# A third of each attention mask made on GpSimd instead of ScalarE

### What is the reference?

```python
h = relu(layernorm(x))                       # 6144 x 128
H = h @ W.T + b
s, r = H @ a_s, H @ a_r
e = leaky_relu(A * s + A * r.T, 0.2)         # 6144 x 6144
att = softmax(where(A > 0, e, NEG), axis=1)
x = x + att @ H
```

### Which lines change?

For every half from the sixth on, GpSimd writes the first 1024 columns of the mask, by one comparison (is the entry at most 0), and ScalarE writes the other 2048. GpSimd's instruction waits for the half's load, for the mask buffer (the reduction two halves back), and for VectorE's first product of the half before. VectorE's step that reads from PSUM overwrites those 1024 columns, and so waits for the mask of its half.

```diff
--- before.py
+++ after.py
@@ -286,6 +286,7 @@
         relu_ready = sem("relu_ready")
         w_ready = sem("w_ready")
         mask_ready = sem("mask_ready")
+        first_masked = sem("first_masked")
         sums_copied = sem("sums_copied")
         score_vec = Steps(sem("score_vec"), ["product", "from_psum", "leaky"])
         early_vec = Steps(sem("early_vec"), ["product", "leaky"])
@@ -421,6 +422,19 @@
                     row = 64 * c + 32 * part
                     pool.memset(pick[row:row + 1, c, :], 1.0).then_inc(ident_ready, 1)
 
+            def first_columns(n):
+
+                k, c = n // 2, n % 2
+                s = k % SLOTS1
+                pool.wait_ge(half_full[s][c], 16 * len(LOADS[c]) * (k // SLOTS1 + 1))
+                pool.wait_ge(half_max, n - 1)
+                pool.wait_ge(score_vec.sem, score_vec.at(n - 1 - EH, "product"))
+                pool.tensor_scalar(mask[n % 2][:, 0:LW], slot[s][:, c * HALF:c * HALF + LW], 0.0, None,
+                                   ALU.is_le).then_inc(first_masked, 1)
+
+            for n in range(EH + 1, 2 * NT):
+                first_columns(n)
+
 
         @block.scalar
         def _(act):
@@ -547,7 +561,8 @@
                 if not (isinstance(n, int) and n < 2):
                     act.wait_ge(half_max, n - 1)
                 buf = n % 2 if isinstance(n, int) else c
-                act.activation(mask[buf][:], slot[s][:, c * HALF:(c + 1) * HALF], ACT.Relu,
+                a = 0 if isinstance(n, int) and n <= EH else LW
+                act.activation(mask[buf][:, a:], slot[s][:, c * HALF + a:(c + 1) * HALF], ACT.Relu,
                                scale=STEEP, bias=ones[:]).then_inc(mask_ready, 1)
 
             early_masks = [[0], [1], [2, 3]]
@@ -1170,6 +1185,8 @@
                 n = nth(i, s, c)
                 first, rest = (slot[s][:, c * HALF:c * HALF + LW], slot[s][:, c * HALF + LW:(c + 1) * HALF])
                 vec.wait_ge(w_ready, n - EH + 1)
+                if not (isinstance(n, int) and n <= EH):
+                    vec.wait_ge(first_masked, n - EH)
                 vec.scalar_tensor_tensor(first, leaky, s02_col[:, bass.ds(SLOTS1 * i + s, 1)], first,
                                          ALU.add, ALU.mult).then_inc(score_vec.sem, 1)
                 vec.wait_ge(score_vec.sem, score_vec.at(n - EH, "product"))
```

### What did one profiled run look like?

The page is one execution under the profiler, slowest core; times in us unless marked ns, Lnnn a source line. Parts: engine busy times, 40 slices in busy tenths (PEclk is TensorE's granted clock), DMA queues, the critical chain, the costliest instruction groups (busy, mean ns, idle before and its releaser), DMA issues.

```text
span 1651.4 us, 19998 instructions
## 1 busy us (share of the span) xinstructions
PE 1496.9 (91%) x6829; PEld 1074.3 (65%) x6829; DVE 1206.8 (73%) x1725; ACT 1018.8 (62%) x955; POOL 2.1 (0%) x13
## 2 busy tenths in 40 slices
PE   3699999999999999189999999999999999999998
PEld 2355544444455444178878787878788787878787
DVE  5422135444444577899999999999999999999990
ACT  4323100000010212199999999999999999999994
POOL 0000000000000000000000000000000000000000
PEclk9899999999999999589999999999999999999999
DMA  5378698888889986335444444444444544445410
GB/s 200 117 283 286 230 333 303 301 306 309 307 308 350 375 301 216 153 120 176 161 170 167 159 159 159 166 174 175 159 159 162 181 171 160 159 160 174 176 56 11
DMA packets 113322, 338.07 MB, mean 205 GB/s; under 512 B 8576, under 2 KB 57728, under 8 KB 94848
## 3 DMA queue, kind: packets, MB, share of 16 engines
q1 hardware_dynamic: 81792, 312.36, 53.5%
q10 hardware_dynamic: 31488, 25.17, 4.6%
HBM read 321.77 MB, written 15.73 MB: 204 GB/s over the span
## 4 chain that ended last, share of the span: by engine, by line
PE 70%; ACT 12%; issue 9%; DVE 7%; DMA 1%; ACTq 0%; DVEq 0%; SPq 0%
PE psum L710 28%; PE psum L821 24%; PE psum L812 8%; ACT probT L603 6%; ACT mask L550 4%; PE psum L791 2%; PE psum L783 2%; DVE stage L1176 1%; PE psum L687 1%; PE psum L721 1%; ACT feats L454 1%; PE psum L696 1%; PE psum L735 1%; ACT early L593 1%; DVE early L1123 1%
## 5 line engine op out<-in xcount | busy, mean ns | idle before, releaser
L821 PE MATMUL psum<-probT,feats 128*128 128x256 f32 x2304 | 560.6, 386 | 59.2 <-ACT probT L603 59.0
L710 PE MATMUL psum<-ring_mem,gated 128*128 128x512 f32 x1152 | 511.7, 597 | 9.9 <-DMA ring_mem<-in_adj_cols_dram 9.9
L821 PEld LDWEIGHTS psum<-probT,feats 128*128 128x128 f32 x2304 | 415.1, 190 | 132.6 <-ACT probT L603 85.9
L710 PEld LDWEIGHTS psum<-ring_mem,gated 128*128 128x128 f32 x1152 | 218.5, 192 | 261.7 <-issue 249.8
L603 ACT ACTIVATE probT<-psum 128x1024 f32<-128x1024 f32 x288 | 294.0, 1021 | 17.1 <-PE psum L812 17.1
L1185 DVE CUSTOM_DVE_ANT_0 stage<-stage,mask 128x3072 f32<-128x3072 f32 x48 | 161.2, 3359 | 9.1 <-DVE stage L1176 9.1
L1185 DVE CUSTOM_DVE_ANT_0 early<-early,mask 128x3072 f32<-128x3072 f32 x44 | 147.8, 3359 | 8.4 <-DVE early L1176 8.4
L812 PE MATMUL psum<-ident,early 128*128 128x128 f32 x1152 | 151.4, 275 | 1.7 <-ACT early L593 1.7
L812 PE MATMUL psum<-ident,stage 128*128 128x128 f32 x1152 | 149.7, 273 | 1.5 <-ACT stage L593 1.5
L812 PEld LDWEIGHTS psum<-ident,early 128*128 128x128 f32 x1152 | 134.9, 142 | 21.8 <-issue 6.3
L812 PEld LDWEIGHTS psum<-ident,stage 128*128 128x128 f32 x1152 | 133.2, 140 | 20.5 <-issue 3.5
(11 more groups left out here) (123 smaller groups left out, 1116.5 us busy)
## 6 DMA issues: line engine op xcount, KB each, us to landing
ring_mem<-in_adj_cols_dram SPq DMA_DIRECT2D x144, 1024.0 KB, 5.3
early<-in_adj_dram SPq DMA_DIRECT2D x72, 768.0 KB, 5.5
stage<-in_adj_dram SPq DMA_DIRECT2D x72, 768.0 KB, 5.5
early<-in_adj_dram SPq DMA_DIRECT2D x72, 256.0 KB, 3.1
stage<-in_adj_dram SPq DMA_DIRECT2D x72, 256.0 KB, 3.2
scratch<-carry ACTq DMA_DIRECT2D x12, 768.0 KB, 7.9
carry<-scratch ACTq DMA_DIRECT2D x6, 1024.0 KB, 6.0
scratch<-in_x_dram SPq DMA_DIRECT2D x6, 512.0 KB, 4.4
```

Of the source, the lines that this page charges most:

```text
L710: mm = pe.matmul(acc0[g % 3], gated[:, c * CB + j, :], slot0[:, j, :], start=c == 0 and j == 0, stop=c == NC - 1 and j == CB - 1)
L821: mm = pe.matmul(acc1[qs], feats[:, blk, :], probT[v % 2][:, j * 2 * P:(j + 1) * 2 * P], start=blk == 0, stop=blk == NT - 1)
```

### How long did it take before?

| what | before |
|---|---|
| time, median of 3 (lowest to highest) | 1655.62 us (1653.44 to 1656.43) |
| the profiled execution: its own time / span | 1653.15 us / 1651.4 us |
| busy in the span: TensorE, VectorE, ScalarE, GpSimd | 1496.9, 1206.8, 1018.8, 2.1 us |
| the masks in layer 2 (3072 columns each), on ScalarE | 96 of 2.86 us |
| exponentials of a half, on ScalarE | 96 of 2.86 us |
| idle time of ScalarE ahead of the exponentials, for VectorE's row maximum | 11.2 and 6.2 us |
| idle time of VectorE ahead of its mask reduction, for its own leaky step | 9.1 and 8.4 us |

### What was expected?

The prediction took VectorE to set the pace in layer 2's steady part. Its terms summed as 1655.6 - 1 + 7 + 11 = 1673 us; it gave 1672 us, range 1653 to 1698 us.

### What happened to the run time?

New time over old: 1.006, so slower.

The changed kernel takes 1665.11 us (median of six runs, 1662.96 to 1671.74) against 1655.29 us before (six runs): a ratio of 1.006, 95% interval 1.0036 to 1.0084. The loss is about 10 us. The profiled execution took 1664.88 us with a span of 1663.1 us, 11.7 us longer than the span before.

A forecast was written before the change was run, and what follows sets the result against it.

The forecast's parts named there:

- VectorE sets the pace, so ScalarE's saving buys nothing: Steady part of layer 2: about 0.95 us less ScalarE mask work in each of 91 halves gains nothing, as VectorE does not wait for it.
- One microsecond won at the start of layer 2: Start of layer 2, where ScalarE has a backlog: the lighter mask work gains 1 us once.
- 7 us in the 68 halves whose load is in time: Ahead of the leaky step: GpSimd's instruction runs over and holds VectorE about 0.1 us in 68 halves, 7 us.
- 11 us in the 23 halves whose load is late: Gap ahead of the mask reduction: GpSimd starts there and holds it up to 1 us; at half that price, 11 us.
- the case of no loss: Opposite case: the engines do not hold each other up or GpSimd gives way, 1654.5 us; chance within 0.2% 0.32, faster 0.10.
- The clock: Rival from the experiments: lighter ScalarE makes TensorE pause, its clock falls and VectorE pays, time near 1665; no chance given.

### Why was the prediction right, and where its terms were off?

**The cause.** The kernel became 9.8 us slower (1665.11 against 1655.29) because GpSimd's read of the score tile holds VectorE's steps that have two SBUF inputs. It does so only in the halves whose load lands late: the read then begins in the gap between two such steps, or just ahead of one. VectorE's busy time rose by 11.3 us with the same instructions: 16 mask reductions took 3.92 us instead of 3.36 (9.0 us), and five leaky steps were longer by 2.3 us together. With the late halves' masks given back to ScalarE whole, and GpSimd's other 68 instructions kept, the kernel took 1654.52 us against 1655.20 for the kernel before on the same chip, and no step was longer. With GpSimd's comparison added to a ScalarE that made the whole mask, it took 1670.01 us. With a fill that writes the same 1024 columns and reads nothing, in place of the comparison, it took 1655.38 us and no step was longer.

**VectorE sets the pace, so ScalarE's saving buys nothing: right.** Before the change both engines were some 96% busy in the steady stretch, and the busy shares did not tell them apart. What told was the waits there (us in total, times, longest), VectorE's first, all of them, and then ScalarE's for VectorE:

```profile
DVE early L1185 <- DVE early L1176: 6.1, 32, 0.2
DVE stage L1185 <- DVE stage L1176: 5.7, 30, 0.2
DVE early L1164 <- issue: 4.5, 8, 0.6
DVE scratch L1211 <- DVE rinv L1205: 3.1, 15, 0.2
```

```profile
ACT early L593 <- DVE negmax L1197: 8.7, 8, 1.2
ACT stage L593 <- DVE negmax L1197: 3.0, 7, 0.7
```

VectorE never stopped for ScalarE in that stretch, mostly 0.19 us ahead of the mask reduction for its own result, while ScalarE waited for VectorE's row maximum. After the change ScalarE had 74.3 us less to do and waited 59.6 us more for that maximum. With a third of its masks simply left out, and no GpSimd, the kernel took 1654.54 us: the offload is worth nothing within the interval (0.9983 to 1.0016), even for free.

**One microsecond won at the start of layer 2: not seen.** VectorE's stop for TensorE there shrank from 2.46 to 0.44 us, more than was given. But after TensorE's new pauses VectorE waited for it elsewhere, 1.0 and 0.9 us in the steady stretch, and over the layer its waits for TensorE ahead of the step that reads from PSUM came to 2.6 us against 2.7. A gain of this size is also below what the measured times can tell.

**7 us in the 68 halves whose load is in time: this step failed.** It put GpSimd's instruction at 0.9 to 1.2 us, from the fills in the profile, and let all of it hold VectorE, 0.1 us too long for the room ahead of the leaky step. Measured, these halves cost nothing. The comparison is reported for 2.77 us, far more, but only a part at its start holds VectorE: where a leaky step was caught, its 2.28 us began 0.91 us after GpSimd's start. In the ordinary halves it begins 0.93 us after, and is free. In the kernel with the added comparison GpSimd started 0.07 us later, and the leaky step was 0.03 us longer. Two errors nearly cancelled here, a reported duration taken too short and a hold taken as the whole of it: 2.77 us held in full would be, as an estimate, 1.84 us for each of these halves, over 120 us in all. That this term was off by no more than 7 us was luck.

**11 us in the 23 halves whose load is late: right in mechanism, and in size in part by luck.** The sum priced each at half of 1 us; the half was a choice, read from no row. It was 22 halves: 16 at 0.56 us, five at 0.1 to 0.7 us, one free, 11.3 us together. That GpSimd gets its turn in the gap ahead of the reduction is what the trace shows in the 16. Released inside the leaky step it makes almost no way until that step ends (it ends 2.62 to 2.64 us after it, whenever it was released, and takes 2.77 us undisturbed), takes the 0.19 us gap, and the reduction waits for the rest, 0.56 us. The five were not foreseen: there the load landed just ahead of the leaky step, GpSimd was first, and the leaky step was the one held.

The sum was 1673 us and the value given 1672; 1665.11 was measured, 7 us under the value, the size of the term that failed. The range given, 1653 to 1698 us, also took in the case of no loss, so that the time fell into it says little; what bears the forecast out is the longer VectorE steps in the late halves.

The Trainium skill, "SBUF — State Buffer", section "Who interferes with whom", says that a VectorE instruction with two SBUF inputs contends with a GpSimd instruction that reads SBUF and not with one that only writes it. The trace agrees on both sides: 3.92 against 3.36 us with the comparison, 3.36 us with the fill. It says too that a VectorE instruction with at most one SBUF input, outside the modes that use two ports, does not contend. The trace agrees: the step that reads from PSUM took its 1.27 or 1.28 us, as before the change, in all 75 halves in which a comparison ran beside it. The same page has the pair of SBUF ports that the two engines share locked for the whole instruction. There page and measurement differ, and the measurement decides: of 2.77 reported microseconds some 0.9 held VectorE, and for 1.84 us of them a step with two SBUF inputs ran undelayed. How much of the 2.77 us GpSimd spends at work, and how much the profile adds, was not taken apart.

**The clock was not the cause.** It fell to 0.83 in some stretches of 20 us of the changed kernel, after a pause of TensorE of 3.14 us. Over the steady stretch it was 0.97 there and 1.00 before. It fell as well, to 0.98, in the kernel with a third of the masks left out, and to 0.97 in the one with the fill, and neither lost anything (1654.54 and 1655.38 us). In the kernel with the added comparison it stayed at 1.00, and that one lost most (1670.01 us).

### What carries over to other kernels?

Two engines that are both 96% busy are told apart by who waits for whom. Work taken off the one that waits came back here as its idle time (74.3 us less work, 59.6 us more waiting). If GpSimd is to read SBUF beside VectorE, its read has to be over before VectorE's next step with two SBUF inputs, every time; here that meant a start 0.93 us ahead of it, at the head of a step with one SBUF input. A semaphore that orders it behind VectorE does that only while nothing later, such as a load, releases it. The conflict showed here as longer instructions on both engines (3.92 against 3.36 us, up to 4.84 against 2.77 us) and not as a wait, so compare the shortest and the longest of one group before looking at idle time.

### What did the hardware show that was not expected?

- GpSimd's comparison of 128x1024 float32 into 8 bits is reported for 2.77 us, a fill of the same 1024 8-bit columns for 0.95 us. Time that GpSimd spends held up is part of its reported duration, up to 4.84 us. It then ended 2.62 to 2.64 us after the VectorE step that had held it, 16 times out of 16, and held the next one in turn.
- About the first 0.9 us of the comparison is what VectorE's two-input steps have to stay clear of. That this is the reading part is a reading of the ends of the steps and of the run with the fill; the rest of the 2.77 us was not taken apart.
- A fall of TensorE's clock in several pairs of row tiles (0.98 over the steady stretch against 1.00) cost nothing that can be measured where it came alone: 1654.54 against 1655.20 us. VectorE set the pace there.
